# Attention in cycles of 1,024 keys, with one weighted run in each and all seeds of the scores written by ScalarE

**Trace summary.** One profiled execution on the slowest core, in us unless ns is written; L12 is line 12 of the kernel. 1 busy time (PEld: TensorE's weight loads), 2 busy tenths in 40 slices (PEclk: granted clock), 3 DMA queues, 4 the chain that ended last, 5 costly groups with the idle time before them and its releaser, 6 DMA issues.

```text
span 2100.8 us, 47654 instructions
## 1 busy us (share of the span) xinstructions
PE 2014.9 (96%) x19694; PEld 1489.8 (71%) x19694; DVE 1546.6 (74%) x1999; ACT 1237.6 (59%) x1581; POOL 1440.1 (69%) x686
## 2 busy tenths in 40 slices
PE   6999999999999999999999999999999997779998
PEld 5777777777777777777777777777777743335466
DVE  6677777877777778777777787777777727887757
ACT  5666667766666677666666776666666662111333
POOL 3777777777777777777777777777777756633227
PEclk9999999999999999999999999999999997889999
DMA  6301011201010112010101120101010110113222
GB/s 173 87 12 29 14 44 29 64 14 29 14 29 14 44 29 64 14 29 14 29 14 44 29 64 14 29 14 29 14 29 4 50 36 5 71 37 89 76 62 70
DMA packets 46180, 81.95 MB, mean 39 GB/s; under 512 B 7152, under 2 KB 29168, under 8 KB 45584
## 3 DMA queue, kind: packets, MB, share of 16 engines
q1 hardware_dynamic: 45968, 78.90, 14.0%
HBM read 73.83 MB, written 5.05 MB: 38 GB/s over the span
## 4 chain that ended last, share of the span: by engine, by line
PE 81%; DVE 11%; issue 4%; POOL 2%; ACT 1%; DMA 0%; SPq 0%; POOLq 0%; DVEq 0%; ACTq 0%
PE ps L507 19%; PE ps L499 16%; PE ps L473 12%; PE ps L462 11%; PE ps L491 7%; PE ps L670 6%; DVE amx L1305 4%; DVE Otn L1327 2%; PE ps L453 1%; DVE V L1290 1%; PE ps L522 1%; PE ps L650 1%; POOL qm L1770 1%; PE ps L557 1%; DVE KL L1286 1%
## 5 line engine op out<-in xcount | busy, mean ns | idle before, releaser
L1833 POOL TENSOR_TENSOR acc<-acc,PR 128x1024 f32<-128x1024 f32 x480 | 1151.4, 2399 | 349.7 <-ACT PR L1176 310.3
L1305 DVE TENSOR_REDUCE amx<-ps 128x2 f32<-128x1024 f32 x512 | 623.7, 1219 | 192.1 <-PE ps L491 186.6
L1176 ACT ACTIVATE PR<-ps 128x1024 f32<-128x1024 f32 x512 | 518.9, 1020 | 208.9 <-PE ps L499 195.2
L507 PE MATMUL ps<-PR,V 128*64 128x256 f32 x4096 | 500.8, 386 | 0.3 <-ACT PR L1176 0.2
L507 PEld LDWEIGHTS ps<-PR,V 128*64 128x64 f32 x4096 | 271.6, 137 | 164.7 <-issue 27.2
L1027 ACT ACTIVATE ps<-NM 128x1024 f32<-128x1024 f32 x231 | 236.7, 1026 | 203.2 <-DVE V L1290 176.4
L473 PE MATMUL ps<-wv,C 64*128 64x256 f32 x4608 | 315.8, 281 | 1.3
L473 PEld LDWEIGHTS ps<-wv,C 64*128 64x128 f32 x4608 | 305.5, 187 | 12.1 <-issue 4.4
L499 PE MATMUL ps<-qh,KH 64*128 64x256 f32 x2048 | 310.7, 297 | 0.8 <-ACT ps L1027 0.7
L462 PE MATMUL ps<-C,wk 64*128 64x512 f32 x2304 | 305.8, 392 | 2.6 <-DVE wk L1557 1.6
L499 PE MATMUL ps<-ql,KH 64*128 64x256 f32 x2048 | 292.7, 279 | 0.0
(11 more groups left out here) (202 smaller groups left out, 1921.8 us busy)
## 6 DMA issues: line engine op xcount, KB each, us to landing
wk<-wk_split SPq DMA_DIRECT2D x60, 192.0 KB, 3.3
wv<-wv_split SPq DMA_DIRECT2D x30, 384.0 KB, 4.8
bc<-wm_rows SPq DMA_DIRECT2D x32, 256.0 KB, 4.3
we<-in_we SPq DMA_DIRECT2D x10, 768.0 KB, 4.5
craw<-in_ctx SPq DMA_DIRECT2D x28, 256.0 KB, 4.2
wq<-in_wq SPq DMA_DIRECT2D x32, 128.0 KB, 2.9
wo<-in_wo SPq DMA_DIRECT2D x64, 64.0 KB, 2.2
craw<-in_ctx SPq DMA_DIRECT2D x28, 128.0 KB, 4.3
```

Of the source, the lines that this page charges most:

```text
L507: mm = pe.matmul(psO[half(h), :], V[:, c * KT + 2 * hf + k, hd * DH:hd * DH + DH], PR[:, slot, h, k, :], start=(first and hf == 0 and k == ...
L1176: act.activation(PR[:, pr_slot(t, hf), :, :, :].rearrange("p h k n -> p (h k n)"), ps[:, bank:bank + 2, :].rearrange("p h n -> p (h n)"), ...
L1305: dve.tensor_reduce(amx[:, :, t, c], first_max(n) if pair == 0 else psG, AX.X, ALU.max).then_inc(g_max, 1)
L1833: pool.tensor_tensor(flat(acc[:, :, :, :]), flat(acc[:, :, :, :]), flat(PR[:, pr_slot(t, hf), :, :, :]), ALU.add).then_inc(acc_done, 1)
```

**Timings so far.**

| what | value |
|---|---|
| time, median of 3 runs | 2097.81 us |
| span of the profiled execution | 2100.8 us |
| busy: PE, DVE, ACT, POOL | 2014.9 (96%), 1546.6 (74%), 1237.6 (59%), 1440.1 us (69%) |
| chain that ended last | PE 81%, DVE 11% |
| PE busy from 400 to 1600 us, of 300 us each | 298.8, 298.3, 298.2, 298.9 |
| ACT busy in the same four stretches | 199.7, 202.6, 204.9, 198.0 |
| one row-maximum matmul (one for each pair) to the next | 1000.17 to 1052.52 us, 52.35 us |
| drains: KH by ACT, KL and V by DVE | 593, 685, 683 ns each |
| granted clock of PE from 100 to 1600 us | 1.00 |

**Reference program.**

```python
x = x + xattn(layernorm(x), ctx_768, Wq, Wk, Wv, Wo, bo)
x = x + attn(layernorm(x), ...)      # a recurrence over the rows, own projections and layer norm
x = x + ffn(layernorm(x), ...)       # 8 experts, 2 chosen per row, and a shared one

def xattn(x, context, Wq, Wk, Wv, Wo, bo):       # the part that the change touches
    HEADS, DIM_HEAD = 16, 64
    q = (x @ Wq).reshape(b, n, 16, 64).transpose(0, 2, 1, 3)
    k = (context @ Wk).reshape(b, -1, 16, 64).transpose(0, 2, 1, 3)
    v = (context @ Wv).reshape(b, -1, 16, 64).transpose(0, 2, 1, 3)
    sim = jnp.einsum('bhid,bhjd->bhij', q, k) * 64 ** -0.5
    attn = jax.nn.softmax(sim, axis=-1)
    out = jnp.einsum('bhij,bhjd->bhid', attn, v)
    return out.transpose(0, 2, 1, 3).reshape(b, n, 1024) @ Wo + bo
```

**Change tried.** A cycle is now two chunks, 1,024 keys, in four halves (0 to 3). The halves take banks 2, 0, 0 and 0 (each with the next bank), where before halves alternated between banks 0 and 2; both projections of a cycle use banks 2 and 6. Exponentials have four slots in turn (three before), and the four halves are weighted in one run at the cycle's end. ScalarE writes every seed, both heads' banks in one instruction of 1,024 elements; before, VectorE wrote the second head's bank of one of each two halves. ScalarE also takes over the drain of one of the two halves of each V job. The next pair's query projection and the row maximum go ahead of the last weighted run of a pair, and the last pair has code of its own with the old order. The guesses are spread as one ahead of the scores and one behind each of three groups of work (`ROUNDS`). What is not shown below passes the new counters through and adjusts semaphore numbers.

```diff
+        diag, = room(("diag", [P, 2 * RT, P], F32R))
+        NM, V, KH1, KL1, PR, acc, accf, wo, qh, ql, amx, nmx, ones_r, Ou, Otn, zero, warm, st6, mv, rs = room(
+            ("NM", [P, 2, ROWS], F32), ("V", [P, NC * KT, QH * DH], F32), ("KH1", [P, NC, CH], F32R), ("KL1", [P, NC, CH], F32R), ("PR", [P, 4, 2, 2, ROWS], F32),
             ("acc", [P, 2, 2, ROWS], F32), ("accf", [P, 2, ROWS], F32), ("wo", [P, 2, DM], F32), ("qh", [P, 2, ROWS], F32R),
...
-        score_bank = lambda t, hf: 2 * ((t + hf) % 2)
-        low_bank = lambda t: ps[:, 5 if t % NC == 0 else score_bank(t, 0), :]
-        pr_slot = lambda t, hf: 2 if hf else t % 2
+        half_bank = lambda i: 2 if i == 0 else 0
+        last_bank = lambda i: 2 * ((i // 2 + i + 1) % 2)
+        low_bank = ps[:, 2, :]
...
         PER = 2 * NC
-        CHUNK = [0, 4, 1, 5, 2, 6, 3, 7]
+        HALVES = 2 * NC
+        CYCLES = NC // 2
         job_of, side_of = lambda c: c % 4, lambda c: c // 4
-        JOBS = [("V", 4), ("K", 1, 2), ("V", 5), ("K", 1, 3), ("V", 6), ("V", 7), ("K", 2, 0), ("K", 2, 1),
-                ("K", 2, 2), ("K", 2, 3), ("K", 3, 0), ("V", 8), ("K", 3, 1), ("V", 9), ("V", 10), ("V", 11)]
+        chunk_of = lambda i: i // 4 + 4 * (i % 4 // 2)
+        JOBS = [(("V", 4), ("K", 1, 2)), (("V", 5), ("K", 1, 3)), (("V", 6), ("K", 2, 0)), (("V", 7), ("K", 2, 1)),
+                (("K", 2, 2), ("K", 2, 3)), (("V", 8), ("K", 3, 0)), (("V", 9), ("K", 3, 1)), (("V", 10), ("V", 11))]
...
-        NEXT_QUAD = 6
-        ROUNDS = [(None, None, None, None), (0, None, 1, 2), (None, 3, 4, None), (None, 5, 6, None), (7, None, 8, 9),
-                  (None, 10, 11, None), (12, None, 13, 14), (None, 15, None, None)]
-        MIDDLE = {("K", True): 4, ("K", False): 7, ("V", True): 8, ("V", False): 14}
+        ROUNDS = [(4 * u, 4 * u + 1, None, 4 * u + 2, 4 * u + 3) for u in range(CYCLES - 1)] + [(12, 13, 14, 15, None)]
+        MIDDLE = {"K": 6, "V": 12}
...
+            def open_pair(p):
+                if p + 1 < PAIRS:
+                    pe.wait_ge(wq_in[(p + 1) % 2], ((p + 1) // 2 + 1) * 16)
+                    if (p + 1) % (HEADS // 2) == 0:
+                        pe.wait_ge(xn_in, (p + 1) // (HEADS // 2) * 16)
+                    if p:
+                        pe.wait_ge(g_max, 16 * p + 16)
+                    project_q((p + 1) % 2)
+                pe.wait_ge(m_diag, p + 1)
+                row_max()
+            open_pair(0)
...
+                for C in range(2 * CYCLES):
+                    pi, u = C // CYCLES, C % CYCLES
+                    p = it * 2 + pi
+                    H = HALVES * p + 4 * u
+                    if final and pi == 1:
+                        break
+                    rounds = ROUNDS[u]
...
+                    def scores_of(i):
+                        c = chunk_of(4 * u + i)
                         pe.wait_ge(k_lo, 2 * (4 * p + job_of(c)) + side_of(c) + 1)
-                        pe.wait_ge(seeded, 2 * (it * PER + t) + hf + 1)
-                        if t % NC and hf == 0 and more:
-                            pe.wait_ge(seeded_h1, p * (NC - 1) + t % NC)
-                        scores(pi, c, hf, score_bank(t, hf))
...
+                    def job_of_cycle(n, middle):
+                        job = job_at(C, final, n)
+                        if job is None:
...
-                        if s == 0:
-                            pe.wait_ge(q_ready, p + 2)
-                            if p > 1:
+                        if n == 0:
+                            pe.wait_ge(p_ready, H + 1)
+                            if u == 0 and p > 1:
                                 pe.wait_ge(x_added, p - 1)
+                            elif C and job_before(C, final):
+                                wait_drained(pe, it, job_before(C, final), 1)
                         else:
-                            pe.wait_ge(p_ready, 2 * T + 1)
-                            wait_drained(pe, it, t - 1, 1)
-                        project(job, low_bank(t), psB,
-                                (lambda: next_guess(rounds[2])) if rounds[2] is not None else (lambda: None), rounds[0] is not None)
-                    elif rounds[2] is not None:
-                        next_guess(rounds[2])
-                    ahead = s < NC - 1 and not (final and pi == 1)
-                    if ahead:
-                        scores_of(t + 1, 0)
-                    if rounds[3] is not None:
-                        next_guess(rounds[3])
+                            for side in range(2):
+                                wait_drained(pe, it, job_at(C, final, 0), side)
+                        project(job, low_bank, psB, middle)
+                    if u == 0 and p > 1:
+                        pe.wait_ge(ot_ready, p - 1)
+                        pe.wait_ge(wo_in[pi], it * 32)
+                        if C:
+                            wait_drained(pe, it, job_before(C, final), 1)
+                        else:
+                            wait_drained(pe, it - 1, JOBS[-1][1], 1)
+                        project_out(pi, psX)
+                    next_guess(rounds[0])
+                    scores_of(0)
+                    scores_of(1)
+                    next_guess(rounds[1])
+                    job_of_cycle(0, lambda: next_guess(rounds[2]))
+                    scores_of(2)
+                    next_guess(rounds[3])
+                    job_of_cycle(1, lambda: None)
+                    scores_of(3)
+                    next_guess(rounds[4])
+                    if u == CYCLES - 1:
+                        open_pair(p + 1)
                     if pi == 0:
-                        pe.wait_ge(v_sb, 2 * (8 * it + 2 * job_of(c) + 1) + side_of(c) + 1)
-                    if s == 0 and p:
+                        for side in range(2):
+                            pe.wait_ge(v_sb[side], 8 * it + 2 * u + 2)
+                    if u == 0 and p:
                         pe.wait_ge(o_sb, p)
-                    if s == 3 and p:
+                    if u == 1 and p:
+                        pe.wait_ge(l_sb, p)
+                    for i in range(4):
+                        pe.wait_ge(p_ready, H + i + 1)
+                        weighted_sum(p, 4 * u + i)
+                    if u == 0 and p:
+                        pe.wait_ge(fold_done, p)
+                        row_sums(False)
+                    if final and u == CYCLES - 1:
+                        early(7, 1)
...
+            def last_pair(p):
+                def scores_of(i):
+                    c = chunk_of(i)
+                    pe.wait_ge(k_lo, 2 * (4 * p + job_of(c)) + side_of(c) + 1)
+                    pe.wait_ge(seeded, HALVES * p + i + 1)
+                    scores(1, i, last_bank(i))
...
+            def weights(H, bank):
+                act.wait_ge(s_ps, H + 1)
+                if H >= 4:
+                    act.wait_ge(pv_done, H - 3)
+                    act.wait_ge(acc_done, H - 3)
+                act.activation(PR[:, slot_of(H), :, :, :].rearrange("p h k n -> p (h k n)"),
+                               ps[:, bank:bank + 2, :].rearrange("p h n -> p (h n)"), ACT.Exp).then_inc(p_ready, 1)
+            def first_seeds(p):
+                act.wait_ge(nm_ps, p + 1)
+                for i in range(2):
+                    seed(half_bank(i), psN.rearrange("p (h n) -> p h n", h=2))
+            first_seeds(0)
...
+                    def seed_again(i):
+                        act.wait_ge(p_ready, H + i)
+                        act.wait_ge(nm_sb, p + 1)
+                        seed(half_bank(i), NM[:, :, :])
+                    def drain(n):
+                        job = job_at(C, final, n)
+                        if job is None:
+                            return
+                        if it == 0 and C == 0:
+                            act.wait_ge([wk_st, wv_st][n], 96)
+                        if job[0] == "K":
+                            act.wait_ge(k_ps, k_num(it, job) + 1)
+                            for side in range(2):
+                                keys_hi(job[1] % 2, job[2], side, [low_bank, psB][side])
+                        else:
+                            act.wait_ge(v_ps, v_num(it, job) + 1)
+                            values_of(job[1] % 8, 1, psB)
...
-                    if s == 0:
-                        act.wait_ge(nm_ps, p + 1)
-                        row = psN.rearrange("p (h n) -> p h n", h=2)
-                        seed(banks[0], row)
-                        if has_job(t - 1, final):
-                            wait_drained(act, it, t - 1, 0)
-                        seed(banks[1], row)
-                        weights(t, 0)
-                        if final and t == 8:
-                            columns(na, 0, ut_bank, uT[:, 0, :, :], 0)
-                    weights(t, 1)
-                    if s == NC - 1 and more:
+                    renew_hi()
+                    weights(H, half_bank(0))
+                    weights(H + 1, half_bank(1))
```

(153 more changed lines are left out.)

255 lines of the change are left out of this document (103 added, 152 removed).

**Outcome.** Change in run time: +2.0%.

After the change the kernel takes 2140.49 us (median; 2138.24 to 2141.28), before it 2099.25 us in the same comparison: a ratio of 1.0199, 95% interval 1.0184 to 1.0214. It is slower by 41 us, outside the predicted range.

A forecast was written before the change was run, and what follows sets the result against it. TensorE was taken to bound the kernel; 2.8 us added against 2.0 to 2.4 removed a pair gave 12 to 25 us slower over 31 pairs, then weighed to no net change: 2096 us, range 2050 to 2132.

The forecast's parts named there:

- TensorE bounds, and only its stream counts: Between fill and tail TensorE is busy almost throughout, 52.35 us a pair; only what enters or leaves its stream counts.
- Four runs fewer save 1.2 to 1.6 us a pair: Four of a pair's eight weighted runs go, each estimated at 0.3 to 0.4 us of TensorE's time.
- New waits of 2.8 us a pair in three named places: TensorE waits added per pair: 1.4 us at projection 0, 0.6 at the double K cycle, about 0.8 at the pair's end.
- the projection would just cover half 2's exponential and seed: Half 2 waits for exponential and seed, 2.05 us, which the 2.1 us projection just covers.
- Perhaps 0.8 us of small waits: Small waits in a pair that go with the new guess order, perhaps 0.8 us, counted among what is removed.
- The weighing: No net change taken as likeliest, since waits may hide behind each other; faster by over 0.3% 0.43, within 0.17, slower 0.40.

**Why the prediction was wrong.**

The change made the kernel 2% slower (1.0199, interval 1.0184 to 1.0214), because TensorE came to wait in almost every cycle for banks that ScalarE and VectorE had not yet emptied or seeded. Scores and projections of a cycle share two pairs of banks and one single, where before the halves alternated. With three of these dependences loosened at once (a bank of its own for the first projection, half of the weighted run moved in front of the second of two K projections, seeds of 64 columns for halves 2 and 3), and the merged runs kept but for that one, the kernel took 2098.06 us, 0.9993 of the time before. That run left out the guess of the second head, which alone changes nothing (2140.6 us), and most of those seeds' columns, so its result is not the reference's.

**TensorE bounds, and only its stream counts: right.** All of the loss but about 1 us lies before the last pair, at 1.3 us in an ordinary pair. With VectorE taking its seeds back in the new order the kernel took 2143.3 us, so ScalarE's added seeds are not the cause by themselves. It isn't free everywhere, though: the old order with ScalarE's whole seeds alone took 2114.25 us, 0.7% more. There a whole seed stands between both exponentials and the next step's scores; in the new order another wait covers them.

**Four runs fewer save 1.2 to 1.6 us a pair: right, at the upper end.** With three runs of each pair cut in two by the guess that stood ahead of them the kernel took 2181.56 us, 41 us more, 0.44 us a run; by the trace's pair periods 0.41. Four runs fewer thus save about 1.6 us. The Trainium skill's page "TensorEngine Tiling (Array Packing)", section Key Properties, says that a change of tiling mode drains TensorE; the trace agrees, with a guess of 0.44 us between two 128-row runs and 0.23 among 64-row work.

**New waits of 2.8 us a pair in three named places: right in kind, somewhat high.** For the first projection of a cycle, which must wait until ScalarE has taken half 0, 1.4 us a pair were forecast: it was 0.28 us or a little more in three cycles of four and 0.12 in the other, 0.98 a pair. At the second of two K projections 0.6 were forecast: it was 1.33 us there, 0.66 a pair. At the pair's end 0.8 were forecast: the guess ahead of the second projection took 0.60 us for 0.23, and query projection, row maximum and output projection together 0.19 us more than in the old order, about 0.56. That is 2.2 in place of 2.8. That the projection would just cover half 2's exponential and seed was right: half 2 starts 0.12 us behind a V projection's last record, as matmuls do that nothing holds.

**"Perhaps 0.8 us of small waits" gone too: wrong, and the term of the sum that failed.** The pair grew by 1.3 us and the runs saved 1.6, so waits grew by 2.9 us net. The named places hold 2.2 of them, so the small distances elsewhere grew by 0.7 us where they were to shrink by 0.8. Taken apart by the kind of work, as medians of the distances between starts in ordinary pairs, guesses and the waits behind them took 1.94 us a pair more, projections 0.38 more, the pair's end 0.19 more, weighted runs 0.60 less and scores 0.61 less, while by the kernel with cut runs the scores should have gained about 1.0 from four runs fewer. So the small growth sits in projections and scores; which dependence makes it was not tried. Half 3 is one such place: it starts 0.14 us behind the end of its seed, some 0.05 us later than the projection ahead of it would let it.

**The weighing: the step that gave the wrong sign.** The sum stood at 12 to 25 us slower, and was then set to no change, since small waits may hide behind each other. They do, but that works the other way. A wait behind another does not make the first cheaper; it makes its removal worth less. With a bank of its own the first projection ended 0.29 us earlier and half 2 started only 0.19 earlier, since two exponentials and a seed ended just then; half 3 was held by its seed in the same way, and the kernel gained 13 us of the 30 that this wait showed in the trace. With the seed short as well, half 2 started when the projection was done, and the second projection did not start earlier at all, held by the drain of the first. The Trainium skill says on the same page, section PSUM Bottleneck, that tiling speeds TensorE up but not the evacuation of PSUM. No run here compares the two with and without tiling; what this case shows is that the evacuation can be what is waited for, 1.33 us for one K drain, while TensorE was busy 95% of the span.

**What stays open.** Why the loosened kernel, with most of its runs merged, only equals the one before is read from the trace, not tried: the drain before the second projection and the pair's last cycle, 15.03 us in place of 15.12, were not loosened. The 13, 12 and 16 us are shares in that order of removal, not costs of each by itself, and the 16 are what the seeds' length costs in all; the change itself lengthened ScalarE's part of about half of all seeds from 0.60 to 1.03 us. With seeds shared between ScalarE and VectorE in the place of short ones, and the rest as there, 1% of loss stayed (2122.24 us). There VectorE started its share 0.26 us behind ScalarE, after a maximum, and ended when the whole seed would have; and where a batch begins it came to its share after splitting the next context, which cost 7.8 us in nine places. ScalarE's new drain of half of each V job, the order of the guesses and that of the pair's end were never undone by themselves.

**What to carry to other kernels.**

Merging runs of one operand shape is worth what the cut run shows (0.4 us each here), but price it together with what the merged order does to the buffers: for each bank, add up hand-over, reader, next writer and hand-over, and compare it with the matmuls that TensorE has left to put between. Where that margin is below a few tenths of a microsecond count the wait in full; do not discount a sum of waits because they are small or may overlap. Read them from distances between starts, since busy shares hide them, and expect that loosening one gives back only the distance to the next. Measure such a distance at a group's last record where the groups of two heads can run out of step.

**What the runs showed of the hardware.**

- Without the second head's guess the kernel took 2140.6 us, with it 2140.49, so the stream is no shorter. The other head's rows do go on alone, and the projection's first record starts 0.01 us behind the lone guess; but from that guess to the projection's last record it is 2.37 us (1032.29 to 1034.66), as much as a guess of both heads (0.23) and such a projection from first to last record (2.14) take together.
- A seed of 128 elements took ScalarE 0.28 us, one of 512 elements 0.60 and one of 1,024 elements 1.03: about 0.17 us of it do not depend on the size, by the straight line through the three.
- A guess between two runs that use all 128 rows took 0.44 us of TensorE's stream, and 0.23 us among work on 64 rows, though no idle time shows in TensorE's row.
- Where the drain of V held the next K projection, in the kernel with short seeds, the projection started 0.10, 0.26 or 0.35 us behind the end of VectorE's copy.
